# Two gates summed over partitions as two fp32r products each, and the gating moved by two head steps, in an eight-core adaLN block

## The chip, the cores and the metric

The kernel runs on the 8 NeuronCores of one Trainium2 chip. Every core runs the same program on its own part of the data and none waits for another. The metric is the device time in microseconds of the slowest core.

## The reference, cut to what matters

One adaLN transformer block, in float32. Batch 4, sequence 256, width 512, 32 heads of 128.

```
mod = silu(c) @ wmod                     # c is 4x512, wmod 512x(6*512)
sa, ca, ga, sb, cb, gb = mod
ga = sign(ga) * max(|ga|, 0.25)          # the same for gb; sign is +1 at zero
h  = layernorm(x) * (1 + ca) + sa
x  = x + ga * attention(h)               # q, k RMS-normalised over all 4096 columns, + bo
h  = layernorm(x) * (1 + cb) + sb
x  = x + gb * (h @ W.T + bias + lora(h))
```

Of the six vectors of 512 numbers, `ga` and `gb` are the two gates. Near zero they jump from -0.25 to +0.25, so their sign has to come from a product of full precision.

## The kernel before, in words

A core owns 128 query rows of one batch element, and computes keys and values for all 256. The first half of the span projects queries and keys, head pair by head pair. The second half, from about 105 us on, is a loop over the 32 heads, `for n in range(H)`, written out by hand once for each engine; an iteration is called step n here. Order within an engine is program order, and the engines meet only at semaphores.

In step n TensorE issues, in this order: the two transposes of the probabilities of head n+1 (L886), the scores of head n+3 (L874), the products for value chunk n+6 as six fp32r matmuls of 512 columns (L848; only up to n = 25, where the 32 chunks end), the weighing of the values of head n (L896), and the output projection of head n-1 (L904, fp32, 512 columns). VectorE in step n does the row maxima of head n+3 (L618, L621), the low half of value chunk n+7 (L566), where n+6 ends a group of four chunks (n = 1, 5, 9, ..., 25) a copy of one half of the group from PSUM (L632), the normalising of head n+3 (L626, L628), and then whatever of the modulation falls in that step. ScalarE copies the transposed probabilities of head n+1 (L401), makes the high half of chunk n+8 (L352), the exponential of head n+3 (L395, which needs VectorE's maxima), in the same steps as above the other half of the copy (L390), and the copy of head n's output (L407), without which TensorE cannot weigh the values of head n+1.

The four late modulation vectors (two gates GA, GB, then shift SB and scale CB) are threaded into these steps by constants. `MOD_STEP[m]` is the step in which ScalarE multiplies the first quarter of vector m's weights by silu(c) (`weigh_first`, L413); in the three steps behind it VectorE adds the other quarters (`weigh_mod2`, L639). What results is `mod_acc[:, m]`, 128 partitions by 512 float32, which is to be summed over the partitions. For a gate, `sum_gate` (L920) does that at the end of TensorE's step `GATE_STEP[m]` with one matmul of a 128x128 block of ones against the 512 columns, so that every partition receives the row. It goes into a PSUM bank that the transposes use in turn. One step later VectorE reads it twice (`gate_sign`, L645 and L647, ahead of the copy of the value group and the normalising) and finishes the gate with `gate_size` (L653, behind the normalising). The transposes of head `GATE_STEP[m]+3`, issued in step `GATE_STEP[m]+2`, wait for these two reads. For SB and CB, `mod2_columns` (L926) issues four products of 128 columns at the end of step `MOD2_STEP`, and VectorE's `modulation2` (L695), last in its step `MOD2_STEP+1`, reads the result; the transposes of head `MOD2_STEP+3` wait for it.

Once the gates are there, VectorE multiplies them into what they scale: `gate_bo`, `add_x` and `gate_bias` in steps `BO_STEP`, +1 and +2, the four blocks of the feed-forward weights (`gate_ffn`, L672) from `FFN_STEP` on, and `gate_lora` (L676) behind them. `gate_wo` (L681) gates the last three blocks of the output weights from step 28 on. The weights of the vectors are loaded by SyncE in its own loop over n: `MOD_LOAD` says in which step which 1 MB load is issued.

Of the kernel before, what the change touches and what calls it, by code (L numbers as in the profile page):

```python
# [6 lines left out]
F32 = mybir.dt.float32  # L7
F32R = mybir.dt.float32r
ACT = mybir.ActivationFunctionType

NCORES = 8
B, S, D = 4, 256, 512
H, HD = 32, 128
INNER = H * HD
P = 128
KT = D // P
# [28 lines left out]
L_GA, L_GB, L_SB, L_CB = range(4)  # L45
# [3 lines left out]
PIECES = [slice(0, D // 2), slice(D // 2, 3 * D // 4), slice(3 * D // 4, D)]  # L49

WHOLE_HI = 5
MOD_LOAD = {2: 1, 6: 2, 9: 3}
STAGE = [0, 1, 0, 2]
MOD_STEP = [1, 6, 11, 14]
GATE_STEP = [step + KT for step in MOD_STEP[:2]]
MOD2_STEP = [step + KT for step in MOD_STEP[2:]]
BO_STEP = 18
FFN_STEP = 21
GATED_WO = H - 3
STREAM_ORDER = [(j, p) for p in range(PAIRS - 1) for j in "qk"] + [("k", PAIRS - 1), ("q", PAIRS - 1)]  # L60
SLOT = {item: i % RAW for i, item in enumerate(STREAM_ORDER)}
# [5 lines left out]
def after(eng, sem, n):  # L67
    if n > 0:
        eng.wait_ge(sem, n)


def adaln_block(nc, x, c_col, wmod_early, wmod_late, wk, wq, wv, wo, vecs, rows, w_ffn, lora_a_t, lora_b_t, lora_w, out):
    ctx = ExitStack()
    with ctx:
        def sb(name, shape, dt=F32):
            return ctx.enter_context(nc.sbuf_tensor(name, shape, dt))

        def sem(name):
            return ctx.enter_context(nc.semaphore(name))
# [16 lines left out]
        rk = sb("rk", [P, S])  # L96
        ident = sb("ident", [P, P])
        ones = sb("ones", [P, P])
        vec = sb("vec", [P, 5, H])
        gain = sb("gain", [P, H])  # L100
        c_sb = sb("c_sb", [P, KT])
# [27 lines left out]
        ffn = w_raw[:, KT * D:2 * KT * D].rearrange("p (k o) -> p k o", k=KT)  # L129
        lora_a = w_raw[:, 2 * KT * D:(2 * KT + 1) * D].rearrange("p (k r) -> p k r", k=KT)  # L130
        lora_b = w_raw[:, (2 * KT + 1) * D:(2 * KT + 2) * D]
        xn = early[:, 0:2 * D].rearrange("p (t d) -> p t d", t=TT)
        acc_k, acc_q = early[:, 2 * D:3 * D], early[:, 3 * D:4 * D]
        mod_stage = [mod_w2] + [v[:, g:g + 2].rearrange("p g t w -> p (g t) w") for g in (4, 6)]
        mod_acc = early[:, :].rearrange("p (m d) -> p m d", m=4)
# [19 lines left out]
        o_last = bank[1]  # L155
        gate_place = [t_bank[(step + 1) % 2][:, :] for step in GATE_STEP]
        mod2_place = [t_bank[(step + 1) % 2] for step in MOD2_STEP]
# [26 lines left out]
        s_mm, max_done, negmax_done, exp_done, inv_done, prob_ready = (  # L184
            sem("s_mm"), sem("max_done"), sem("negmax_done"), sem("exp_done"), sem("inv_done"), sem("prob_ready"))
        t_mm, pT_copied, pv_mm, o_ready = sem("t_mm"), sem("pT_copied"), sem("pv_mm"), sem("o_ready")
        mod2_first = sem("mod2_first")
        mod2_weighed, gate_mm, gate_part, gate_read, gate_ready, mod2_mm, mod2_ready = (
            sem("mod2_weighed"), sem("gate_mm"), sem("gate_part"), sem("gate_read"), sem("gate_ready"), sem("mod2_mm"), sem("mod2_ready"))
        bo_gated, x_bo_ready, gb_bias_ready, ffn_gated = sem("bo_gated"), sem("x_bo_ready"), sem("gb_bias_ready"), sem("ffn_gated")  # L190
# [23 lines left out]
        def _(sp):  # L214
# [61 lines left out]
            for n in range(H):  # L276
                if n + WV_SLOTS + LEAD < CHUNKS:
                    load_wv(n + WV_SLOTS + LEAD)
                if n in MOD_LOAD:
                    load_mod2(MOD_LOAD[n])  # L280
                if n == 3 * HPG:
# [21 lines left out]
        def _(act):  # L303
            act.dma_start(vec[:, :, :], vecs).then_inc(small_in, 16)
            act.dma_start(lora_col[:, 0:1], lora_w).then_inc(small_in, 16)
            act.wait_ge(const_ready, 1)
            nc.scalar.activation(table[:, 0:1], ones[:, 0:1], ACT.Exp)
            act.wait_ge(c_in, 16)
            nc.scalar.activation(silu[:, 0], c_sb[:, :], ACT.Exp, scale=-1.0).then_inc(c_exp, 1)
            act.wait_ge(var_ready, 1)  # L310
# [93 lines left out]
            def copy_o(n):  # L404
# [2 lines left out]
                nc.scalar.activation(oT[:, n % 2], o_place(n), ACT.Identity,  # L407
                                     bias=vec[:, VEC_BV, n:n + 1]).then_inc(o_ready, 1)

            def weigh_first(m):  # L410

                act.wait_ge(mod2_in[m], 16)
                nc.scalar.activation(mod_acc[:, m], mod_stage[STAGE[m]][:, 0], ACT.Copy, scale=silu[:, 2, 0:1]).then_inc(mod2_first, 1)  # L413
# [9 lines left out]
            for n in range(H):  # L423
                if n + 1 < H:
                    copy_pT(n + 1)
                if n + WV_SLOTS < CHUNKS:
                    hi_wv(n + WV_SLOTS)
                if n + AHEAD < H:
                    exp(n + AHEAD)
                if (n + LEAD) % KT == KT - 1 and n + LEAD < CHUNKS:  # L430
                    copy_v((n + LEAD) // KT)
                copy_o(n)
                if n in MOD_STEP:
                    weigh_first(MOD_STEP.index(n))

            nc.scalar.activation(table[:, 3:4], ones[:, 0:1], ACT.Sqrt)

# [15 lines left out]
        def _(dve):  # L453
# [180 lines left out]
            def weigh_mod2(m, k):  # L634
                if k == 1:
                    dve.wait_ge(mod2_first, m + 1)
                else:
                    dve.wait_ge(mod2_weighed, (KT - 1) * m + k - 1)
                nc.vector.scalar_tensor_tensor(out=mod_acc[:, m], in0=mod_stage[STAGE[m]][:, k], scalar=silu[:, 2, k:k + 1],  # L639
                                               in1=mod_acc[:, m], op0=ALU.mult, op1=ALU.add).then_inc(mod2_weighed, 1)  # L640

            def gate_sign(m):

                dve.wait_ge(gate_mm, m + 1)
                nc.vector.tensor_scalar(gates[:, m], gate_place[m], 0.0, -0.5, ALU.is_ge, ALU.add).then_inc(gate_part, 1)  # L645
                dve.wait_ge(gate_part, m + 1)
                nc.vector.scalar_tensor_tensor(out=mod_acc[:, m], in0=gates[:, m], scalar=4.0, in1=gate_place[m],  # L647
                                               op0=ALU.mult, op1=ALU.mult).then_inc(gate_read, 1)

            def gate_size(m):  # L650

                dve.wait_ge(gate_read, m + 1)
                nc.vector.scalar_tensor_tensor(out=gates[:, m], in0=mod_acc[:, m], scalar=2 * LEAST_GATE, in1=gates[:, m],  # L653
                                               op0=ALU.max, op1=ALU.mult).then_inc(gate_ready, 1)
# [50 lines left out]
            for n in range(H):  # L705
                if n + AHEAD < H:
                    maxima(n + AHEAD)
                if n + LEAD + 1 < CHUNKS:
                    lo_wv(n + LEAD + 1)
                for m in (L_GA, L_GB):  # L710
                    if n == GATE_STEP[m] + 1:
                        gate_sign(m)
                if (n + LEAD) % KT == KT - 1 and n + LEAD < CHUNKS:
                    copy_v((n + LEAD) // KT)
                if n + AHEAD < H:
                    normalise(n + AHEAD)
                for m in range(4):
                    if MOD_STEP[m] < n < MOD_STEP[m] + KT:
                        weigh_mod2(m, n - MOD_STEP[m])
                for m in (L_GA, L_GB):  # L720
                    if n == GATE_STEP[m] + 1:
                        gate_size(m)
                if n == BO_STEP:
                    gate_bo()
                if n == BO_STEP + 1:
                    add_x()
                if n == BO_STEP + 2:
                    gate_bias()
                if FFN_STEP <= n < FFN_STEP + KT:
                    gate_ffn(n - FFN_STEP)  # L730
                if n == FFN_STEP + KT:
                    gate_lora()
                for m in range(2):
                    if n == MOD2_STEP[m] + 1:
                        modulation2(m)
                if GATED_WO <= n + 1 < H:
                    gate_wo(n + 1)
                if n == GATED_WO + 1:
                    gate_earlier()
# [29 lines left out]
        def _(pe):  # L769
            mm = nc.tensor.matmul  # L770
# [105 lines left out]
            def transposes(n):  # L876
                pe.wait_ge(prob_ready, n + 1)
                after(pe, pT_copied, n - 1)
                for m in (L_GA, L_GB):
                    if n == GATE_STEP[m] + 3:  # L880
                        pe.wait_ge(gate_read, m + 1)
# [33 lines left out]
                    last.then_inc(wo_mm, 1)  # L915

            def sum_gate(m):
                pe.wait_ge(mod2_weighed, (KT - 1) * (m + 1))
                pe.wait_ge(pT_copied, GATE_STEP[m] + 2)
                mm(gate_place[m], ones[:], mod_acc[:, m], start=True, stop=True).then_inc(gate_mm, 1)  # L920

            def mod2_columns(m):
                pe.wait_ge(mod2_weighed, (KT - 1) * (m + 1))
# [145 lines left out]
```

## Time and profile before

| | us |
|---|---|
| median of 3 runs | 223.45 |
| lowest and highest | 223.06, 224.51 |
| the profiled execution | 224.03 |
| its span on the slowest core | 222.2 |
| spans of the 8 cores | 219.2 to 222.2 |

| engine | busy us | share of the span | instructions |
|---|---|---|---|
| PE (matmuls) | 213.4 | 96% | 1348 |
| PEld (weight loads) | 182.6 | 82% | 1348 |
| VectorE (DVE) | 148.6 | 67% | 392 |
| ScalarE (ACT) | 113.2 | 51% | 257 |
| GpSimd (POOL) | 0.9 | 0% | 8 |

A busy time is a sum of instruction records. For TensorE the records overlap, so that a matmul's mean duration is not the time that it adds; the distance from one start to the next, or the chain of waits, which counts each stretch once, tells that. The granted TensorE clock is 0.999 to 1.000 of the full 2.4 GHz on all cores.

### The profile page before, as it was taken

How to read it: one execution, taken by the hardware profiler on the slowest of the kernel's cores; microseconds unless marked ns; L12 is line 12 of the kernel's file. 1: busy time of each engine (PE TensorE's matmuls, PEld its weight loads, DVE VectorE, ACT ScalarE, POOL GpSimd, SP SyncE). 2: the span in 40 equal slices, each digit the busy share in tenths (PEclk: the TensorE clock that was granted, in tenths of full speed). 3: DMA queues.
4: the chain of work that ended last, by engine and by line, in shares of the span. 5: the costliest groups of instructions: out<-in, count | busy, mean ns of one | idle time of the engine just before them, and what ended most of it. 6: DMA issues, size and time to landing. Idle time of an engine off the chain costs nothing.

```text
span 222.2 us, 3976 instructions; the slowest of 8 cores (219.2 to 222.2 us)
## 1 busy us (share of the span) xinstructions
PE 213.4 (96%) x1348; PEld 182.6 (82%) x1348; DVE 148.6 (67%) x392; ACT 113.2 (51%) x257; POOL 0.9 (0%) x8
## 2 busy tenths in 40 slices
PE   6797999999999999999999999999999999999985
PEld 6797999999999999997877677767767777776865
DVE  1676568693948888837676586777767667756551
ACT  5024434563434654626676575666747466556430
POOL 1000000000000000000000000000000000000000
PEclk9999999999999999999999999999999999999999
DMA  5999689899997793079138967997999532323101
GB/s 102 296 284 335 227 238 342 261 223 304 232 348 267 246 340 143 3 199 272 48 65 131 278 211 220 289 288 157 173 363 231 109 84 61 96 80 118 41 0 47
DMA packets 17011, 43.07 MB, mean 194 GB/s; under 512 B 2144, under 2 KB 2656, under 8 KB 16352
## 3 DMA queue, kind: packets, MB, share of 16 engines
q1 hardware_dynamic: 16704, 42.74, 66.8%
q8 instruction: 11, 0.18, 0.3%
q10 hardware_dynamic: 288, 0.08, 0.2%
q14 instruction: 8, 0.07, 0.1%
HBM read 42.55 MB, written 0.26 MB: 193 GB/s over the span
## 4 chain that ended last, share of the span: by engine, by line
PE 84%; DMA 6%; DVE 3%; ACT 2%; SPq 1%; issue 1%; DVEq 0%; ACTq 0%
PE bank L790 19%; PE bank L848 17%; PE bank L785 13%; PE bank L904 10%; PE bank L874 6%; DMA w_raw<-wq 6%; PE bank L896 6%; PE bank L886 3%; PE bank L998 2%; PE bank L816 2%; PE bank L937 1%; PE bank L911 1%; SPq L216 1%; PE bank L926 1%; PE bank L920 1%
## 5 line engine op out<-in xcount | busy, mean ns | idle before, releaser
L848 PE MATMUL bank<-w_hi,hcat 128*128 128x512 f32 x128 | 45.3, 435 | 0.4 <-DVE v L632 0.4
L790 PE MATMUL bank<-hcat,w_hi 128*128 128x256 f32 x240 | 44.8, 287 | 0.0
L790 PEld LDWEIGHTS bank<-hcat,w_hi 128*128 128x128 f32 x240 | 37.2, 191 | 0.0
L790 PE MATMUL bank<-hcat,w_lo 128*128 128x256 f32 x120 | 33.9, 283 | 0.0
L785 PE MATMUL bank<-h,w_raw 128*128 128x128 f32 x256 | 31.3, 275 | 1.2 <-DMA w_raw<-wq 1.2
L785 PEld LDWEIGHTS bank<-h,w_raw 128*128 128x128 f32 x256 | 30.1, 192 | 1.5 <-DMA w_raw<-wq 1.4
L904 PE MATMUL bank<-wo_raw,oT 128*128 128x512 f32 x58 | 29.7, 594 | 0.0
L848 PEld LDWEIGHTS bank<-w_hi,hcat 128*128 128x128 f32 x128 | 23.8, 189 | 5.2 <-DVE v L632 0.9
L618 DVE CUSTOM_DVE_ANT_0 work<-bank,rk 128x256 f32<-128x256 f32 x32 | 13.6, 424 | 20.8 <-PE bank L874 19.5
L848 PE MATMUL bank<-w_lo,hcat 128*128 128x512 f32 x64 | 25.2, 394 | 0.0
L401 ACT ACTIVATE work<-bank 128x256 f32<-128x256 f32 x32 | 12.3, 384 | 23.2 <-PE bank L886 23.1
L395 ACT ACTIVATE work<-work,negmax,rms 128x256 f32<-128x256 f32 x32 | 19.2, 600 | 8.7 <-DVE negmax L621 8.6
L790 PEld LDWEIGHTS bank<-hcat,w_lo 128*128 128x128 f32 x120 | 22.9, 191 | 0.0
L316 ACT ACTIVATE w_hi<-w_raw 128x1024 fp32r<-128x1024 f32 x14 | 14.8, 1058 | 15.2 <-issue 15.2
L566 DVE TENSOR_TENSOR w_lo<-wv_raw,w_hi 128x512 fp32r<-128x512 f32 x32 | 21.8, 685 | 0.3 <-ACT w_hi L352 0.3
L504 DVE TENSOR_TENSOR w_lo<-w_raw,w_hi 128x1024 fp32r<-128x1024 f32 x14 | 17.1, 1220 | 7.3 <-ACT w_hi L316 7.3
L886 PEld LDWEIGHTS bank<-ident,work 128*128 128x128 f32 x64 | 8.6, 141 | 15.8 <-issue 11.2
L896 PEld LDWEIGHTS bank<-work,v 128*128 128x128 f32 x128 | 18.9, 190 | 3.0 <-issue 0.7
L896 PE MATMUL bank<-work,v 128*128 128x128 f32 x128 | 19.5, 275 | 0.3 <-ACT oT L407 0.3
L352 ACT ACTIVATE w_hi<-wv_raw 128x512 fp32r<-128x512 f32 x32 | 19.5, 623 | 0.0
L874 PE MATMUL bank<-kT,qT 128*128 128x256 f32 x64 | 18.9, 380 | 0.0
L343 ACT ACTIVATE work<-kT 128x512 f32<-128x512 f32 x15 | 9.4, 628 | 16.4 <-DVE kT L542 16.4
(138 smaller groups left out, 277.3 us busy)
## 6 DMA issues: line engine op xcount, KB each, us to landing
w_raw<-wq SPq DMA_DIRECT2D x16, 512.0 KB, 6.6
wv_raw<-wv SPq DMA_DIRECT2D x32, 256.0 KB, 7.7
wo_raw<-wo SPq DMA_DIRECT2D x32, 256.0 KB, 4.5
w_raw<-wk SPq DMA_DIRECT2D x14, 512.0 KB, 7.4
wv_raw<-wmod_early SPq DMA_DIRECT2D x4, 512.0 KB, 9.0
w_raw<-wmod_late SPq DMA_DIRECT2D x2, 1024.0 KB, 8.0
v<-wmod_late SPq DMA_DIRECT2D x2, 1024.0 KB, 9.1
w_raw<-wk SPq DMA_DIRECT2D x4, 256.0 KB, 14.2
```

Of the source, the lines that this page charges most:

```text
L316: nc.scalar.activation(hi_pair[:, p % SPLIT], raw_pair[:, SLOT["k", p]], ACT.Copy).then_inc(w_hi_done, 2)
L352: nc.scalar.activation(hi_chunk[:, c % WV_SLOTS], raw_chunk[:, c % WV_SLOTS], ACT.Copy).then_inc(wv_hi, 1)
L395: nc.scalar.activation(prob[n % PROBS], scaled[n % 2], ACT.Exp, scale=rms[:, 4, 0:1], bias=negmax[:, n % 2:n % 2 + 1], accum_out=rowsum[:, ...
L504: nc.vector.tensor_tensor(lo_pair[:, p % SPLIT], raw_pair[:, SLOT["k", p]], hi_pair[:, p % SPLIT].bitcast(F32), ALU.subtract).then_inc(w_l ...
L566: nc.vector.tensor_tensor(lo_chunk[:, s], raw_chunk[:, s], hi_chunk[:, s].bitcast(F32), ALU.subtract).then_inc(wv_lo, 1)
L785: return mm(q_place(n), raw_pair[:, SLOT["q", n // 2], n % 2, k, :], h[:, k, 0:OWN], start=k == 0, stop=k == KT - 1)
L790: last = mm(k_place(n), lhs[:, s, n % 2, k, :], hcat[:, k, rhs], start=k == 0 and i == 0, stop=k == KT - 1 and i == 2)
L848: last = mm(v_bank[t][:, :], hcat[:, k, lhs], rhs[:, s], start=k == 0 and i == 0, stop=k == KT - 1 and i == 2)
L874: mm(s_bank[n % 2][:, 0:S], qT[:, n], kT[:, n], start=True, stop=True).then_inc(s_mm, 1)
L886: last = nc.tensor.transpose(t_bank[n % 2][:, k * P:(k + 1) * P], prob[n % PROBS][:, k * P:(k + 1) * P], ident[:])
L896: last = mm(o_place(n), v[:, n // HPG, k, n % HPG * HD:(n % HPG + 1) * HD], pT[n % 2][:, k, :], start=k == 0, stop=k == TT - 1)
L904: mm(sum_bank[:, :], oT[:, n % 2], wo_raw[:, n % WO_RAW], start=n == 0, stop=n == GATED_WO - 1).then_inc(wo_mm, 1)
```

## The change

Each gate's weighed row is split into two halves of the type fp32r, as the kernel already does with keys' and values' weights: ScalarE copies `mod_acc[:, m]` into `acc_hi` as fp32r, VectorE subtracts it from `mod_acc[:, m]` into `acc_lo`, and `sum_gate` sums both over the partitions with two fp32r matmuls of 512 columns that accumulate in the same bank, against a block of ones of the type fp32r that ScalarE makes at the start. The two operations come last in their engines' steps: `acc_high` two steps ahead of `GATE_STEP`, `acc_low` one step ahead of it. `GATE_STEP` is therefore five steps behind `MOD_STEP` and no longer four, and the constants are moved: GA is summed in step 6 (was 5), GB in step 12 (was 10), SB and CB in steps 17 and 20 (were 15 and 18). The gating of the attention bias starts in step 20 (was 18), of the feed-forward weights in step 23 (was 21), which ends in step 26, and `gate_lora` is in step 27 (was 25). The load of CB's weights is issued in SyncE's step 10 (was 9).

```diff
--- before.py
+++ after.py
@@ -49,13 +49,13 @@
 PIECES = [slice(0, D // 2), slice(D // 2, 3 * D // 4), slice(3 * D // 4, D)]
 
 WHOLE_HI = 5
-MOD_LOAD = {2: 1, 6: 2, 9: 3}
+MOD_LOAD = {2: 1, 6: 2, 10: 3}
 STAGE = [0, 1, 0, 2]
-MOD_STEP = [1, 6, 11, 14]
-GATE_STEP = [step + KT for step in MOD_STEP[:2]]
+MOD_STEP = [1, 7, 13, 16]
+GATE_STEP = [step + KT + 1 for step in MOD_STEP[:2]]
 MOD2_STEP = [step + KT for step in MOD_STEP[2:]]
-BO_STEP = 18
-FFN_STEP = 21
+BO_STEP = 20
+FFN_STEP = 23
 GATED_WO = H - 3
 STREAM_ORDER = [(j, p) for p in range(PAIRS - 1) for j in "qk"] + [("k", PAIRS - 1), ("q", PAIRS - 1)]
 SLOT = {item: i % RAW for i, item in enumerate(STREAM_ORDER)}
@@ -96,6 +96,8 @@
         rk = sb("rk", [P, S])
         ident = sb("ident", [P, P])
         ones = sb("ones", [P, P])
+        ones_r = sb("ones_r", [P, P], F32R)
+        acc_split = sb("acc_split", [P, 2, D], F32R)
         vec = sb("vec", [P, 5, H])
         gain = sb("gain", [P, H])
         c_sb = sb("c_sb", [P, KT])
@@ -129,6 +131,7 @@
         ffn = w_raw[:, KT * D:2 * KT * D].rearrange("p (k o) -> p k o", k=KT)
         lora_a = w_raw[:, 2 * KT * D:(2 * KT + 1) * D].rearrange("p (k r) -> p k r", k=KT)
         lora_b = w_raw[:, (2 * KT + 1) * D:(2 * KT + 2) * D]
+        acc_hi, acc_lo = acc_split[:, 0], acc_split[:, 1]
         xn = early[:, 0:2 * D].rearrange("p (t d) -> p t d", t=TT)
         acc_k, acc_q = early[:, 2 * D:3 * D], early[:, 3 * D:4 * D]
         mod_stage = [mod_w2] + [v[:, g:g + 2].rearrange("p g t w -> p (g t) w") for g in (4, 6)]
@@ -184,7 +187,7 @@
         s_mm, max_done, negmax_done, exp_done, inv_done, prob_ready = (
             sem("s_mm"), sem("max_done"), sem("negmax_done"), sem("exp_done"), sem("inv_done"), sem("prob_ready"))
         t_mm, pT_copied, pv_mm, o_ready = sem("t_mm"), sem("pT_copied"), sem("pv_mm"), sem("o_ready")
-        mod2_first = sem("mod2_first")
+        mod2_first, acc_hi_ready, acc_lo_ready = sem("mod2_first"), sem("acc_hi_ready"), sem("acc_lo_ready")
         mod2_weighed, gate_mm, gate_part, gate_read, gate_ready, mod2_mm, mod2_ready = (
             sem("mod2_weighed"), sem("gate_mm"), sem("gate_part"), sem("gate_read"), sem("gate_ready"), sem("mod2_mm"), sem("mod2_ready"))
         bo_gated, x_bo_ready, gb_bias_ready, ffn_gated = sem("bo_gated"), sem("x_bo_ready"), sem("gb_bias_ready"), sem("ffn_gated")
@@ -305,6 +308,7 @@
             act.dma_start(lora_col[:, 0:1], lora_w).then_inc(small_in, 16)
             act.wait_ge(const_ready, 1)
             nc.scalar.activation(table[:, 0:1], ones[:, 0:1], ACT.Exp)
+            nc.scalar.activation(ones_r[:, :], ones[:, :], ACT.Copy).then_inc(acc_hi_ready, 1)
             act.wait_ge(c_in, 16)
             nc.scalar.activation(silu[:, 0], c_sb[:, :], ACT.Exp, scale=-1.0).then_inc(c_exp, 1)
             act.wait_ge(var_ready, 1)
@@ -407,6 +411,11 @@
                 nc.scalar.activation(oT[:, n % 2], o_place(n), ACT.Identity,
                                      bias=vec[:, VEC_BV, n:n + 1]).then_inc(o_ready, 1)
 
+            def acc_high(m):
+                act.wait_ge(mod2_weighed, (KT - 1) * (m + 1))
+                after(act, gate_mm, m)
+                nc.scalar.activation(acc_hi, mod_acc[:, m], ACT.Copy).then_inc(acc_hi_ready, 1)
+
             def weigh_first(m):
 
                 act.wait_ge(mod2_in[m], 16)
@@ -432,6 +441,9 @@
                 copy_o(n)
                 if n in MOD_STEP:
                     weigh_first(MOD_STEP.index(n))
+                for m in (L_GA, L_GB):
+                    if n == GATE_STEP[m] - 2:
+                        acc_high(m)
 
             nc.scalar.activation(table[:, 3:4], ones[:, 0:1], ACT.Sqrt)
 
@@ -639,6 +651,10 @@
                 nc.vector.scalar_tensor_tensor(out=mod_acc[:, m], in0=mod_stage[STAGE[m]][:, k], scalar=silu[:, 2, k:k + 1],
                                                in1=mod_acc[:, m], op0=ALU.mult, op1=ALU.add).then_inc(mod2_weighed, 1)
 
+            def acc_low(m):
+                dve.wait_ge(acc_hi_ready, m + 2)
+                nc.vector.tensor_tensor(acc_lo, mod_acc[:, m], acc_hi.bitcast(F32), ALU.subtract).then_inc(acc_lo_ready, 1)
+
             def gate_sign(m):
 
                 dve.wait_ge(gate_mm, m + 1)
@@ -720,6 +736,9 @@
                 for m in (L_GA, L_GB):
                     if n == GATE_STEP[m] + 1:
                         gate_size(m)
+                for m in (L_GA, L_GB):
+                    if n == GATE_STEP[m] - 1:
+                        acc_low(m)
                 if n == BO_STEP:
                     gate_bo()
                 if n == BO_STEP + 1:
@@ -915,9 +934,11 @@
                     last.then_inc(wo_mm, 1)
 
             def sum_gate(m):
-                pe.wait_ge(mod2_weighed, (KT - 1) * (m + 1))
+
+                pe.wait_ge(acc_lo_ready, m + 1)
                 pe.wait_ge(pT_copied, GATE_STEP[m] + 2)
-                mm(gate_place[m], ones[:], mod_acc[:, m], start=True, stop=True).then_inc(gate_mm, 1)
+                mm(gate_place[m], ones_r[:], acc_hi, start=True, stop=False)
+                mm(gate_place[m], ones_r[:], acc_lo, start=False, stop=True).then_inc(gate_mm, 1)
 
             def mod2_columns(m):
                 pe.wait_ge(mod2_weighed, (KT - 1) * (m + 1))
```

## Rows read from the trace of the kernel before

**Rows 1.** The page: lines of parts 1, 5 and 6.

```profile
PE 213.4 (96%) x1348; PEld 182.6 (82%) x1348; DVE 148.6 (67%) x392; ACT 113.2 (51%) x257; POOL 0.9 (0%) x8
...
L785 PE MATMUL bank<-h,w_raw 128*128 128x128 f32 x256 | 31.3, 275 | 1.2 <-DMA w_raw<-wq 1.2
...
L848 PEld LDWEIGHTS bank<-w_hi,hcat 128*128 128x128 f32 x128 | 23.8, 189 | 5.2 <-DVE v L632 0.9
...
v<-wmod_late SPq DMA_DIRECT2D x2, 1024.0 KB, 9.1
```

**Rows 2.** The chain that ended last, steps 5 to 7: start us, us, what.

```profile
123.50 0.43 PE bank L874 x2
123.93 1.39 PE bank L848 x6
...
126.62 0.86 PE bank L920 x2
127.70 0.43 PE bank L874 x2
...
131.28 0.43 PE bank L874 x2
```

**Rows 3.** Groups of instructions by line, 105 to 206 us: what the split's operations cost.

```profile
L566 DVE TENSOR_TENSOR w_lo<-wv_raw,w_hi 128x512 fp32r<-128x512 f32 x26 | 17.8, 685 | 0.0
...
L352 ACT ACTIVATE w_hi<-wv_raw 128x512 fp32r<-128x512 f32 x25 | 15.6, 624 | 0.0
```

**Rows 4.** VectorE in order of time, step 6: start us, us, line, instruction.

```profile
128.17 0.43 DVE L618 CUSTOM_DVE_ANT_0 work<-bank,rk 128x256 f32<-128x256 f32 x1 [1.67 <-PE bank L874]
...
130.64 0.16 DVE L626 RECIPROCAL rowinv<-rowsum 128x1 f32<-128x1 f32 x1
...
131.10 0.69 DVE L653 SCALAR_TENSOR_TENSOR h<-early,h 128x512 f32<-128x512 f32 x1
131.75 0.42 DVE L618 CUSTOM_DVE_ANT_0 work<-bank,rk 128x256 f32<-128x256 f32 x1
```

**Rows 5.** VectorE in order of time, steps 17 and 19.

```profile
167.53 0.42 DVE L618 CUSTOM_DVE_ANT_0 work<-bank,rk 128x256 f32<-128x256 f32 x1 [1.03 <-PE bank L874]
...
169.98 0.75 DVE L639 SCALAR_TENSOR_TENSOR early<-v,silu,early 128x512 f32<-128x512 f32 x1
...
175.11 0.42 DVE L618 CUSTOM_DVE_ANT_0 work<-bank,rk 128x256 f32<-128x256 f32 x1 [1.70 <-PE bank L874]
...
176.96 0.69 DVE L663 TENSOR_TENSOR x_sb<-row_bc,x_sb 128x512 f32<-128x512 f32 x1
177.56 0.16 DVE L695 TENSOR_SCALAR mod<-bank 128x4 f32<-128x4 f32 x1
```

**Rows 6.** The chain that ended last, steps 19 and 20.

```profile
174.63 0.43 PE bank L874 x2
...
178.28 0.43 PE bank L874 x2
```

**Rows 7.** VectorE in order of time, steps 26 to 28.

```profile
200.18 0.16 DVE L626 RECIPROCAL rowinv<-rowsum 128x1 f32<-128x1 f32 x1 [0.76 <-ACT work L395]
...
200.75 0.42 DVE L618 CUSTOM_DVE_ANT_0 work<-bank,rk 128x256 f32<-128x256 f32 x1
...
202.14 0.16 DVE L626 RECIPROCAL rowinv<-rowsum 128x1 f32<-128x1 f32 x1 [0.76 <-ACT work L395]
...
202.78 0.42 DVE L618 CUSTOM_DVE_ANT_0 work<-bank,rk 128x256 f32<-128x256 f32 x1
```

**Rows 8.** ScalarE in order of time, steps 27 and 28.

```profile
202.01 0.35 ACT L407 ACTIVATE oT<-bank,vec 128x128 f32<-128x128 f32 x1
...
204.04 0.35 ACT L407 ACTIVATE oT<-bank,vec 128x128 f32<-128x128 f32 x1
```

**Rows 9.** TensorE in order of time, steps 28 and 29.

```profile
202.58 0.61 PE L896 MATMUL bank<-work,v 128*128 128x128 f32 x4
...
204.53 0.68 PE L896 MATMUL bank<-work,v 128*128 128x128 f32 x4 [0.27 <-ACT oT L407]
```

## The prediction, on record before the result

> **What bounds the kernel now.** I read the page first. TensorE is busy for 96% of the span, VectorE for 67%, ScalarE for 51% [rows 1]. Then I read the chain that ended last, in order of time, because mean durations of overlapping matmuls say little about what one of them adds. From 105 us on it is almost nothing but TensorE: in step 5 the scores start at 123.50, the six value products behind them take 1.39 us, and at the step's end stands the gate's sum, L920, 0.86 us in two passes [rows 2]. So the loop over heads is bound by TensorE, and a matmul shortened there shortens the span, unless TensorE then waits for somebody. A step without extras lasts 3.34 us: from scores to scores step 5 takes 127.70 - 123.50 = 4.20, less 0.86 for the gate. The step behind it takes 131.28 - 127.70 = 3.58 [rows 2]. The 0.24 us above 3.34 are the wait of its successor's transposes for VectorE's two reads of the gate.
>
> Then I asked where the other engines have no slack, since the change moves work on them. The same chain leaves TensorE in two sorts of places: behind each late modulation vector, and at the end of the loop, from step 26 on, where the value products are over and a step lasts only some 2 us. Those two places decide this case.
>
> **The sum over partitions, part by part.** Removed: two fp32 matmuls of 512 columns, 0.86 us each [rows 2]. Added: four fp32r matmuls of 512 columns. The row for such a one is the value products, 1.39 / 6 = 0.23 us each [rows 2], so a pair costs 0.46 and each gate saves 0.40: **-0.80 us** for both, all of it on the path. Bounds: from 0 (a pair as dear as the fp32 one) to 0.86 each if it vanished. I take 0.23, since these rows have the same type and width and also load new weights each time. Those weight loads are 0.189 us each and lie beside the running matmuls [rows 1]: six loads and six matmuls would otherwise not fit into 1.39 us.
>
> There is a rule that speaks against this. The Trainium skill, "TensorE: Matmul & The Clock Gate", Part 3, says that a weight load overlaps with matmuls in flight only if it goes to another group of rows of the array. By that rule every one of the four products would pay its load as well. By the rows it does not; rival C gives its price.
>
> **The two roundings.** `acc_high` costs ScalarE 0.62 and `acc_low` VectorE 0.69 us [rows 3], twice each. ScalarE's comes last in steps 4 and 10 and waits for VectorE's third weighing in that step; behind it queue the copy of the transposed probabilities, the high half of a value chunk and an exponential, which become up to some 0.4 us late. What they feed TensorE is wanted a step later, so nothing stops. VectorE's comes last in steps 5 and 11. Step 5 is the tighter one, as it also has a copy of a value group; VectorE was idle for 1.67 us behind it [rows 4]. Of that, 0.86 goes with the gate's sum, which has left this step, and 0.61 goes to the subtraction, so some 0.2 is left. Without that cover step 6's maxima would be some tenths late, and the probabilities from them are wanted two steps later. The low half is then ready at about 127.1 in the clock of before, some 3 us ahead of step 6's end, where TensorE waits for it. Cost **0**. The block of ones in fp32r costs ScalarE at most 0.35 us (a 128x128 activation, [rows 8]) at the start, ahead of silu. There the first query product waits 1.2 us for the load of its weights [rows 1], which covers it. Cost 0; uncovered 0.35.
>
> **The gates moved.** GA is summed in step 6 and read in step 7. VectorE's order there is that of step 6 before, so the wait of 0.24 stays. GB is read in step 13, which, unlike step 11, also has a copy of a value group. From the maxima to the end of both reads it takes 130.64 - 128.17 = 2.47 us [rows 4]. The copy stands behind the reads and adds 0.60 (from the maxima on, the last piece of work starts 169.98 - 167.53 = 2.45 later in a step with a copy and 176.96 - 175.11 = 1.85 in one without, [rows 5]). Then come the normalising (131.10 - 130.64 = 0.46) and `gate_size` with 0.65 [rows 4]. Together 4.18 us, where the next maxima are due 3.58 after the last. They are 0.60 late. Step 14 needs 1.85 + 0.75 = 2.60 of its 3.34, so the 0.60 is given back within that step. The copied bank is wanted by the value products of step 14, over 0.5 us behind the copy's end. Cost **0**; if not covered, 0.60 and up to 1.25 with `gate_size`.
>
> **SB and CB moved.** SB's columns are read in step 18, in company like that of step 16 before: no change. CB's are read in step 21. Before it was step 19: there the read starts at 177.56, 2.45 behind the maxima, as the last of VectorE's step [rows 5], and TensorE's next scores come 178.28 - 174.63 = 3.65 after the last, which is 0.31 over 3.34 [rows 6]. So TensorE already waits for this read. Step 21 has the copy of a value group as well, ahead of `add_x` and the read. Nothing takes it up, as the read is already late: **+0.60 us**, between 0 (if the copy falls into waits) and 0.69 (a whole operation of this width).
>
> **The gating of the feed-forward weights moved.** It ends in steps 26 and 27 and no longer in 24 and 25. Steps 26 and 27 are the short ones. At their end TensorE, VectorE and ScalarE hand the work round: the maxima of head n+3, then its exponential, then on the same queue the copy of head n's output, then TensorE's weighing of head n+1. Step 26 before: the normalising starts at 200.18 and the maxima of head 30 at 200.75, with a gap of 0.11 behind its 0.46 [rows 7]. With the 0.65 of `gate_ffn(3)` between them they start at 200.18 + 0.46 + 0.65 = 201.29, 0.54 late. The exponential and the copy of output 27 are then 0.54 late, 202.55 for 202.01 [rows 8]. TensorE's weighing of head 28 follows such a copy by 0.49 (204.53 - 204.04, [rows 8, 9]): 203.04 for 202.58 [rows 9], so 0.46 lost. In step 27 the normalising starts at 202.14 + 0.54 = 202.68, `gate_lora` at 203.14, and the maxima of head 31 at 203.79, where they were at 202.78 [rows 7]. These maxima are on the chain before: the weighing of head 29 already waits for the copy of output 28 behind them [rows 9]. So everything from there is 203.79 - 202.78 = 1.01 late. From there to the store the order is as before, and I count nothing as taken up. **+1.01 us**; at least 0.46 (if only the first slip counts) and at most 1.38 (two whole operations of 0.69).
>
> **Loads.** CB's load is issued one step later, but used two steps later; it takes 9.1 us [rows 1] and has six steps of over 3.3 us. `load_wv` and `load_wo` queued behind it have four steps or more in hand. Cost 0; gone, it would be ScalarE that waits.
>
> **The sum**: -0.80 + 0.60 + 1.01 = +0.81 us. It is made against the profiled execution, 222.2 us of span and 224.03 in all, so 223.0 and 224.84. That execution is 0.58 above the median of the three runs, 223.45; against the median the forecast is 223.45 + 0.81 = **224.3 us**, 0.4% slower. Its own range, with the bounds of the two collisions (0 to 0.69, 0.46 to 1.38), is -0.3 to +1.3, and the median of a few runs, which spread over 1.4 us, adds some 0.5 either way.
>
> **Rivals.**
> A. The end of the loop hides the two operations, and only the collision with CB costs: -0.80 + 0.60 = -0.20, 223.25 us, so not slower. For it: VectorE has idle time in these steps, before each normalising. Against: that idle time is a wait in an in-order queue, and the moved operations come behind it, directly ahead of maxima that start 0.11 behind them [rows 7].
> B. Both collisions are absorbed and only the shorter sums count: 222.65. For it: both are of 0.6 us in a loop where VectorE is a third idle. Against: TensorE already waits at both places [rows 6, 9].
> C. The pair of fp32r products pays its loads: 2 x (0.19 + 0.21) = 0.80 instead of 0.46 (512 columns at the full 2.4 GHz are 0.21 us), or the new type saves nothing and the change does not do what it says. Then the sum is +1.5, 225.0. Against: 1.39 us for six products with their loads [rows 2].
> D. Step 13: the copy behind the gate's reads ends so late that the value products of step 14 wait, and `gate_size` pushes step 14's maxima further, so that copy and `gate_size` show as 0.60 + 0.65 on top: 225.5. It decides from the point where the copy ends more than 0.5 us later than worked out. Against: the reckoning above; for: 4.18 us of work in a step of 3.58.
>
> **Chances**: forecast 0.62, A 0.12, B 0.09, C 0.07, D 0.06, and 0.04 for what I have not seen, on either side. The likeliest gives the time. The range reaches from 222.9 (A with the spread of a median, B mostly outside) to 225.4 (C, and the forecast with both bounds up; D outside). A measurement of this kernel can tell about 1%, 2.2 us, from no change. No case reaches that far alone: faster by more 0.02, within 0.94, slower by more 0.04 (D with the spread).
>
> **What would show it.** Right: L920 as fp32r, with 0.46 in the chain in steps 6 and 12; 0.24 behind each still there; from the scores of step 21 to those of step 22 some 4.25 us; VectorE with a 512-column product directly ahead of the maxima of heads 30 and 31, and TensorE waiting in steps 28 and 29 for ScalarE's copy of the output, with 1.0 us more than before from step 26 to the end. Wrong: no longer wait in step 22 (A or B for that part), weighings of steps 28 and 29 at their old distance from step 26 (A), 0.8 for the pair (C), or value products of step 14 that wait (D). The forecast fails as a whole if the new kernel comes out below 223.

## The result, and the profile after

The changed kernel takes 224.19 us (median of 22 runs), the kernel before 223.33 us beside it (22 runs). The ratio is 1.0036, with a 95% interval of 1.0019 to 1.0053: slower by 0.8 us (0.4 to 1.2). The forecast was 0.81 us. The ratio and its interval leave out one slow run of the changed kernel (253 us, with a granted clock of 0.82 on four of its cores) and two of the kernel before (254 us). On the page only small things have moved:

```profile
span 222.4 us, 3982 instructions; the slowest of 8 cores (219.9 to 222.4 us)
PE 212.9 (96%) x1348; PEld 182.3 (82%) x1348; DVE 149.3 (67%) x394; ACT 113.8 (51%) x260; POOL 0.9 (0%) x8
```

TensorE's busy time fell by 0.5 us and the span did not follow, so the page says only that the time went somewhere else. Where it went is seen by laying the steps side by side. The table has the distance from the scores of one step to those of the next, from the records of TensorE in order of time, as the median over the 8 cores. Steps that are not listed last 3.33 to 3.35 us in both kernels, but for step 0, 2.48 in both.

| steps | before | after | difference |
|---|---|---|---|
| sum of GA (5 before, 6 after) | 4.21 | 3.81 | -0.40 |
| behind it (6, 7) | 3.58 | 3.58 | 0 |
| sum of GB (10, 12) | 4.21 | 3.81 | -0.40 |
| behind it (11, 13) | 3.58 | 3.58 | 0 |
| columns of SB (15, 17), behind them (16, 18) | 4.24, 3.71 | 4.24, 3.70 | 0 |
| columns of CB (18, 20) | 4.22 | 4.22 | 0 |
| behind them (19, 21) | 3.64 | 4.23 | +0.59 |
| scores of step 26 to weighing of step 29 | 6.38 | 7.29 | +0.91 |

The rows add up to +0.70. That is the loop up to the weighing of step 29; what lies ahead of step 0 and behind that weighing comes in the section on the prediction. The chain that ended last in the changed kernel shows the same (start us, us, what; L893 are the scores, L867 the value products, L923 the projection, L915 the weighing):

```profile
178.90 0.89 PE bank L947 x8
180.01 0.43 PE bank L893 x2
180.44 1.40 PE bank L867 x6
181.86 0.69 DVE v L644
182.93 0.68 DVE x_sb L679
183.83 0.41 PE bank L905 x2
184.24 0.43 PE bank L893 x2
...
197.60 0.43 PE bank L893 x2
...
200.51 0.86 PE bank L923 x2
202.38 0.69 DVE w_raw L692
203.06 0.34 DVE work L630
203.75 0.33 issue
204.73 0.68 PE bank L915 x4
```

In step 21 the chain now leaves TensorE for the copy of the value group (L644) and `add_x` (L679) ahead of CB's read, and step 21 lasts 184.24 - 180.01 = 4.23 us. At the end of the loop it leaves TensorE for `gate_lora` (L692) and the maxima behind it (L630). Before, that part of the chain had no gating in it.

The two fp32r products in TensorE's own order of time, with the projection ahead of them and the transposes of the next step behind them:

```profile
128.88 0.59 PE L923 MATMUL bank<-wo_raw,oT 128*128 128x512 f32 x1
128.91 0.79 PE L940 MATMUL bank<-acc_split,ones_r 128*128 128x512 f32 x1
129.54 0.39 PE L941 MATMUL bank<-acc_split,ones_r 128*128 128x512 f32 x1
129.78 0.38 PE L905 MATMUL bank<-ident,work 128*128 128x128 f32 x2
```

The 0.79 is no price: that record begins while the last pass of the projection still runs. The price is seen where a chain passes through both products, in the version that reads first (e6 below), step 6:

```profile
128.29 0.86 PE bank L923 x2
129.15 0.23 PE bank L940
129.37 0.23 PE bank L941
129.60 0.22 PE bank L905 x2
```

0.46 us for the pair, where the fp32 sum took 0.86 [rows 2].

The end of the loop, VectorE in order of time in the changed kernel:

```profile
199.46 0.17 DVE L638 RECIPROCAL rowinv<-rowsum 128x1 f32<-128x1 f32 x1 [0.76 <-ACT work L399]
199.66 0.35 DVE L640 TENSOR_SCALAR work<-work,rowinv 128x256 f32<-128x256 f32 x1
199.93 0.69 DVE L688 TENSOR_TENSOR w_raw<-w_raw,h 128x512 f32<-128x512 f32 x1
200.53 0.42 DVE L630 CUSTOM_DVE_ANT_0 work<-bank,rk 128x256 f32<-128x256 f32 x1
...
201.91 0.16 DVE L638 RECIPROCAL rowinv<-rowsum 128x1 f32<-128x1 f32 x1 [0.76 <-ACT work L399]
...
202.38 0.69 DVE L692 TENSOR_TENSOR w_raw<-w_raw,h 128x512 f32<-128x512 f32 x1
202.98 0.42 DVE L630 CUSTOM_DVE_ANT_0 work<-bank,rk 128x256 f32<-128x256 f32 x1
```

From the normalising of step 26 to the maxima of head 31 it takes 202.98 - 199.46 = 3.52 us, where it took 202.78 - 200.18 = 2.60 [rows 7]. The whole 0.92 is the two gating operations, L688 and L692, which stand directly ahead of maxima. They add 0.60 us each, 1.20 together; the other 0.28 fell into gaps that stood ahead of these two maxima before (e5 below). The 0.76 us in brackets are VectorE's wait for the exponential. That idle time is as long as before and lies ahead of the normalising, where the gating operations behind it in the queue cannot use it.

### The profile page after: what moved, and what is told of

Same layout as the page of the kernel before. It is cut to its first block, busy times and chain, and to the rows that moved or that the text cites. A ratio compares the mean times of both kernels' runs of the same rounds, so it can differ in the third digit from the quotient of the medians.

```text
span 222.4 us, 3982 instructions; the slowest of 8 cores (219.9 to 222.4 us)
## 1 busy us (share of the span) xinstructions
PE 212.9 (96%) x1348; PEld 182.3 (82%) x1348; DVE 149.3 (67%) x394; ACT 113.8 (51%) x260; POOL 0.9 (0%) x8
## 4 chain that ended last, share of the span: by engine, by line
PE 77%; DMA 9%; DVE 5%; issue 3%; ACT 3%; SPq 1%; DVEq 0%; ACTq 0%
PE bank L867 17%; PE bank L809 16%; PE bank L804 10%; PE bank L923 10%; PE bank L893 6%; PE bank L915 6%; DMA wv_raw<-wmod_early 5%; PE bank L905 3%; DMA w_raw<-wk 3%; PE bank L1019 2%; PE bank L835 2%; PE bank L958 1%; PE bank L930 1%; PE bank L947 1%; DVE work L630 1%
## 5 line engine op out<-in xcount | busy, mean ns | idle before, releaser
L867 PE MATMUL bank<-w_hi,hcat 128*128 128x512 f32 x128 | 45.3, 434 | 0.4 <-DVE v L644 0.4
L923 PE MATMUL bank<-wo_raw,oT 128*128 128x512 f32 x58 | 29.7, 594 | 0.0
L867 PEld LDWEIGHTS bank<-w_hi,hcat 128*128 128x128 f32 x128 | 23.8, 189 | 5.2 <-DVE v L644 0.9
L630 DVE CUSTOM_DVE_ANT_0 work<-bank,rk 128x256 f32<-128x256 f32 x32 | 13.5, 423 | 20.4 <-PE bank L893 19.6
L867 PE MATMUL bank<-w_lo,hcat 128*128 128x512 f32 x64 | 25.2, 394 | 0.0
L915 PEld LDWEIGHTS bank<-work,v 128*128 128x128 f32 x128 | 18.9, 190 | 4.0 <-issue 1.7
L578 DVE TENSOR_TENSOR w_lo<-wv_raw,w_hi 128x512 fp32r<-128x512 f32 x32 | 21.8, 684 | 0.3 <-ACT w_hi L356 0.3
L915 PE MATMUL bank<-work,v 128*128 128x128 f32 x128 | 19.6, 276 | 0.9 <-ACT oT L411 0.9
L893 PE MATMUL bank<-kT,qT 128*128 128x256 f32 x64 | 18.9, 380 | 0.0
```

The costliest lines, as they stand in the source:

```text
L578: nc.vector.tensor_tensor(lo_chunk[:, s], raw_chunk[:, s], hi_chunk[:, s].bitcast(F32), ALU.subtract).then_inc(wv_lo, 1)
L630: nc.vector.tensor_tensor_reduce(scaled[i], s_bank[i][:, 0:S], rk[:, :], 1.0, LOWEST, ALU.mult, ALU.max, rowmax[:, i:i + 1]).then_inc(max_ ...
L867: last = mm(v_bank[t][:, :], hcat[:, k, lhs], rhs[:, s], start=k == 0 and i == 0, stop=k == KT - 1 and i == 2)
L893: mm(s_bank[n % 2][:, 0:S], qT[:, n], kT[:, n], start=True, stop=True).then_inc(s_mm, 1)
L915: last = mm(o_place(n), v[:, n // HPG, k, n % HPG * HD:(n % HPG + 1) * HD], pT[n % 2][:, k, :], start=k == 0, stop=k == TT - 1)
L923: mm(sum_bank[:, :], oT[:, n % 2], wo_raw[:, n % WO_RAW], start=n == 0, stop=n == GATED_WO - 1).then_inc(wo_mm, 1)
```

## The experiments

All expectations and ratios have the kernel before as the base. The edits are shown against the changed kernel, but for e4, which is shown against the kernel before. Where the expectations give the stretch at the end of the loop as 6.2 and 7.1 us, that is by the chain (198.32 to 204.53 before, 197.60 to 204.73 after); by the records, medians over the cores, the same stretch is 6.38 and 7.29, and the measured values below are by the records.

**e1_ffn21**: the gating of the feed-forward weights back where it was.

```diff
-FFN_STEP = 23
+FFN_STEP = 21
```

> The changed kernel with FFN_STEP back at 21, everything else as changed. Theory: the two gating operations in steps 26 and 27 delay the maxima of heads 30 and 31, which costs 0.9 to 1.0 us; without them the time falls to about 0.2 us below the kernel before (ratio 0.999), and from the scores of step 26 to the weighing of step 29 it is 6.2 us again instead of 7.1. Rival A (the end of the loop hides them): the time stays at +0.8 us (1.0036) and that stretch at 7.1 us or wherever something else puts it.

The stretch at the end is 6.38 us, as before the change: the 0.91 us there are these two operations. The time missed what I expected: 1.0015 (0.9982 to 1.0049), and the steps say why. Step 21 became 4.83 us, 0.60 more than in the changed kernel. Its chain:

```profile
181.98 0.69 DVE v L644
182.68 0.08 DVE rowinv L638
...
183.05 0.68 DVE x_sb L679
183.73 0.60 DVE w_raw L688
184.34 0.08 DVE mod L711
184.42 0.14 issue
184.55 0.41 PE bank L905 x2
```

Moved back, `gate_ffn(0)` (L688) falls into step 21 ahead of CB's read, the third operation of 0.60 us in front of it. My expectation had left that operation out. It gives a test of the second collision by dose, which I had not planned: step 19 of the kernel before, with no extra operation ahead of the read, lasts 0.30 us more than a plain step, step 21 with one 0.89, and with two 1.49.

**e2_cb_early**: CB's read ahead of everything else that is late in step 21.

```diff
+                if n == MOD2_STEP[1] + 1:
+                    modulation2(1)
                 if (n + LEAD) % KT == KT - 1 and n + LEAD < CHUNKS:
                     copy_v((n + LEAD) // KT)
...
-                for m in range(2):
-                    if n == MOD2_STEP[m] + 1:
-                        modulation2(m)
+                if n == MOD2_STEP[0] + 1:
+                    modulation2(0)
```

> The changed kernel with VectorE's read of CB's columns taken ahead of the copy of the value group, the normalising and add_x in step 21. Theory: TensorE's wait behind step 21 is for this read and for nothing else, so the whole 0.9 us goes (0.6 that the move added and 0.3 that was there before), step 21 lasts 3.34 us, and the time is +0.8 - 0.9 = -0.1 us against the kernel before. Rival: something else in step 21 is late too (the normalising of head 24, or the copied bank), then step 21 keeps 0.3 us or more above 3.34.

Step 21 lasts 3.34 us, a plain step; the end stays at 7.29. The ratio is 0.9966 (0.9929 to 1.0004), so the time alone does not tell this version from the kernel before; the step does. The wait behind step 21 was for this read alone, all 0.89 us of it, with the same work in VectorE's step.

**e3_split_only**: the split with the positions of the kernel before.

```diff
-MOD_LOAD = {2: 1, 6: 2, 10: 3}
+MOD_LOAD = {2: 1, 6: 2, 9: 3}
-MOD_STEP = [1, 7, 13, 16]
+MOD_STEP = [1, 6, 11, 14]
-BO_STEP = 20
-FFN_STEP = 23
+BO_STEP = 18
+FFN_STEP = 21
```

> The split alone: the changed kernel with the load of CB, MOD_STEP, BO_STEP and FFN_STEP as before, so that GA is summed in step 6, GB in step 11, SB and CB in 15 and 18. Theory: -0.80 us against the kernel before (ratio 0.9964), a step with a gate 3.80 us instead of 4.20, no new wait from the two roundings. Rival: the roundings, now in steps 4, 5, 9 and 10 with copies of value groups in 5 and 9, make VectorE or ScalarE late and some tenths come back as waits behind steps 6 or 11.

The ratio is 0.9959 (0.9925 to 0.9993). The gates' steps last 3.81 us each, those behind them 3.58, the end 6.38, and every other step what it lasted before. From the scores of step 0 to those of step 26 it is 89.86 us, where the kernel before has 90.66: the 0.80. No roundings show, although ScalarE's for GB now stands in step 9 beside a copy of a value group.

**e4_moves_only**: the fp32 sums, at the positions of the changed kernel.

```diff
-MOD_LOAD = {2: 1, 6: 2, 9: 3}
+MOD_LOAD = {2: 1, 6: 2, 10: 3}
-MOD_STEP = [1, 6, 11, 14]
-GATE_STEP = [step + KT for step in MOD_STEP[:2]]
+MOD_STEP = [1, 7, 13, 16]
+GATE_STEP = [step + KT + 1 for step in MOD_STEP[:2]]
-BO_STEP = 18
-FFN_STEP = 21
+BO_STEP = 20
+FFN_STEP = 23
```

> The moves alone: the kernel before with the constants of the changed one (GATE_STEP five behind MOD_STEP), its fp32 sums kept. Theory: +0.60 for CB's read and +0.92 to 1.01 for the end of the loop, so +1.5 to +1.6 us (ratio 1.007). Rival B (the moves cost nothing and the loss comes from the split, by its roundings or its waits): ratio 1.000.

The ratio is 1.0051 (1.0018 to 1.0084). Steps 6 and 12 last 4.21 us, step 21 4.23, the end 7.28. By the steps that is 0.62 + 0.90 = 1.52 us (ratio 1.0068), inside the interval. With e3 this splits the change in two: one half wins 0.8, the other loses 1.5.

**e5_ffn22**: one gating operation in the short steps instead of two.

```diff
-FFN_STEP = 23
+FFN_STEP = 22
```

> The changed kernel with FFN_STEP 22, so that of the gating of the feed-forward and lora weights only gate_lora falls into the short steps, into step 26. Theory: head 30's maxima are 0.54 late, the weighing of step 28 0.46, but the maxima of head 31 only some 0.4; the stretch from the scores of step 26 to the weighing of step 29 is 6.2 + 0.4 = 6.6 us, between the 6.2 with FFN_STEP 21 and the 7.1 with 23, and the time +0.2 us against the kernel before. Rival: any operation in the short steps costs its whole 0.69, or only the one in step 27 costs anything (6.2).

The end takes 6.68 us, 0.30 more than with none and 0.61 less than with two; the ratio is 1.0008 (0.9989 to 1.0028). The first operation costs half of its 0.60 us and the second all of it. Maxima that follow the normalising without a gap start 0.47 us behind it (201.24 to 201.71 in this run). In the kernel before it was 0.57 in step 26 and 0.64 in step 27 [rows 7]: gaps of 0.10 and 0.17, which the first operation fills. The 0.4 I expected was 0.1 too much.

**e6_reads_first**: the split at the old positions (the constants as in e3), and every read of a sum directly behind the maxima of its step.

```diff
                 if n + AHEAD < H:
                     maxima(n + AHEAD)
-                if n + LEAD + 1 < CHUNKS:
-                    lo_wv(n + LEAD + 1)
                 for m in (L_GA, L_GB):
                     if n == GATE_STEP[m] + 1:
                         gate_sign(m)
+                for m in range(2):
+                    if n == MOD2_STEP[m] + 1:
+                        modulation2(m)
+                if n + LEAD + 1 < CHUNKS:
+                    lo_wv(n + LEAD + 1)
...
-                for m in range(2):
-                    if n == MOD2_STEP[m] + 1:
-                        modulation2(m)
```

> The split alone, with the constants of the kernel before, and all of VectorE's reads of the four sums (gate_sign for GA and GB, modulation2 for SB and CB) directly behind the maxima of their step instead of behind the low half of a value chunk or last. Theory: the 0.24 behind each gate and the 0.33 and 0.31 behind SB and CB go, 1.1 us in all on top of the 0.80 of the split: -1.9 us against the kernel before (ratio 0.9915). Rival: the low half of a chunk, now up to 1.4 us later, makes the next step's value products wait, or a later wait takes the place of the ones removed; then it stays near the split alone.

The ratio is 0.9922 (0.9891 to 0.9953), 1.7 us less than before. All four steps behind a sum last 3.34 us, as plain ones. From step 0 to step 26 it is 88.74 us, 1.92 less than before and 1.12 less than with the split alone. VectorE in step 7 of this version:

```profile
130.29 0.42 DVE L630 CUSTOM_DVE_ANT_0 work<-bank,rk 128x256 f32<-128x256 f32 x1 [1.86 <-PE bank L893]
...
130.84 0.69 DVE L661 TENSOR_SCALAR h<-bank 128x512 f32<-128x512 f32 x1
131.56 0.69 DVE L663 SCALAR_TENSOR_TENSOR early<-h,bank 128x512 f32<-128x512 f32 x1
132.16 0.69 DVE L578 TENSOR_TENSOR w_lo<-wv_raw,w_hi 128x512 fp32r<-128x512 f32 x1
```

Both reads of the gate are over at 132.2, ahead of the transposes that want the bank; the low half of the chunk (L578) is 1.3 us later and nobody waits for it.

**e7_fill_idle, e7_again**: the changed kernel with its two gating operations still in steps 26 and 27, but ahead of the normalising.

```diff
+                if n == FFN_STEP + KT - 1:
+                    gate_ffn(n - FFN_STEP)
+                if n == FFN_STEP + KT:
+                    gate_lora()
                 if n + AHEAD < H:
                     normalise(n + AHEAD)
...
-                if FFN_STEP <= n < FFN_STEP + KT:
+                if FFN_STEP <= n < FFN_STEP + KT - 1:
                     gate_ffn(n - FFN_STEP)
-                if n == FFN_STEP + KT:
-                    gate_lora()
```

> The changed kernel with the two gating operations still in steps 26 and 27, but each directly ahead of the normalising of its step instead of behind it, where VectorE idles 0.76 us for the exponential. Theory: it is the place in the queue and not the amount of work that costs; 0.60 us of work fit into 0.76 of idle, the stretch from the scores of step 26 to the weighing of step 29 is 6.38 us as in the kernel before (7.29 in the changed one), and the time is 0.8 - 0.9 = -0.1 us against the kernel before (ratio 0.999). Rival: the amount of work in the short steps costs; then it stays at 7.0 us or more.

> The same kernel as e7_fill_idle, since its first runs fell, with the kernel before beside it, on cores whose granted clock was 0.94 to 0.96 and whose times spread over 3 us. Theory, at full clock: 6.38 us from the scores of step 26 to the weighing of step 29 and a ratio of 0.999 to the kernel before. Rival: the ratio of 1.013 of the first runs belongs to the kernel; then some step of the loop is longer than in the changed kernel at full clock too.

The first runs fell on a chip with granted clocks of 0.93 to 0.97, on which the kernel before took 231.13 us. The ratio there is 1.0134 (1.0058 to 1.0209), which misses what I expected; the times spread over 5 us, and why this version did worse on that chip was not found out. At full clock the ratio is 1.0014 (0.9988 to 1.0041), so the 1.0134 is not what this kernel does at full clock. In both profiles the stretch at the end is back at 6.38 us. At full clock every other step lasts what it does in the changed kernel, so the steps up to the weighing of step 29 give 0.9991, just inside the interval. The time alone does not show the 0.9 us: the changed kernel stands at 1.0036 (1.0019 to 1.0053), and the two intervals overlap. VectorE in steps 26 and 27 at full clock:

```profile
199.10 0.69 DVE L688 TENSOR_TENSOR w_raw<-w_raw,h 128x512 f32<-128x512 f32 x1
199.94 0.16 DVE L638 RECIPROCAL rowinv<-rowsum 128x1 f32<-128x1 f32 x1
...
200.51 0.42 DVE L630 CUSTOM_DVE_ANT_0 work<-bank,rk 128x256 f32<-128x256 f32 x1
...
201.06 0.69 DVE L692 TENSOR_TENSOR w_raw<-w_raw,h 128x512 f32<-128x512 f32 x1
201.91 0.16 DVE L638 RECIPROCAL rowinv<-rowsum 128x1 f32<-128x1 f32 x1 [0.16 <-ACT work L399]
```

The gating operation fills the time in which VectorE waited 0.76 us for the exponential; of that wait 0.16 is left. In this stretch the two operations cost nothing once they stand in front of the wait instead of behind it: the place decides, not the amount.

**e8_end_order, e8_again, e6_again**: e6 with two changes of order in the last steps.

```diff
-                if n + AHEAD < H:
+                if n + AHEAD < H and n + LEAD < CHUNKS:
                     exp(n + AHEAD)
...
                 copy_o(n)
+                if n + AHEAD < H and n + LEAD >= CHUNKS:
+                    exp(n + AHEAD)
...
-                if GATED_WO <= n + 1 < H:
-                    gate_wo(n + 1)
                 if n == GATED_WO + 1:
                     gate_earlier()
-            attention_part()
+                    attention_part()
+                if GATED_WO <= n + 1 < H:
+                    gate_wo(n + 1)
```

> The version with the split alone and VectorE's reads first, and two changes of order in the last steps: from step 26 on ScalarE copies the output of head n ahead of the exponential of head n+3, and VectorE does the gating and adding of the earlier heads' sum ahead of the gating of the last block of output weights. Theory: the wait of the weighing of step 29 for the copy behind the exponential goes, so the stretch from the scores of step 26 to the weighing of step 29 falls from 6.38 to 5.9 us, and the time from -1.8 to -2.2 us against the kernel before (ratio 0.990). Rival: the normalising of head 31 or the landing of the last block of output weights takes the wait's place, and it stays at 0.992.

> The same kernel as e8_end_order, for the same reason. Theory, at full clock: 5.87 us in that stretch, as in the first profile, and a ratio of 0.990. Rival: what is won there is waited for behind it (the last block of output weights, or the sum's gating), and the ratio is that of e6, 0.992.

> The same kernel as e6_reads_first, beside the two others on the same chip, to compare e8 with it. Theory: ratio 0.992, and 0.5 us more than e8. Rival: no difference from e8.

The first run of e8 shared that chip, too (0.9983, 0.9940 to 1.0026). At full clock e8 stands at 0.9903 (0.9873 to 0.9933) and e6 at 0.9927 (0.9896 to 0.9957). The stretch at the end is 5.87 us in both profiles of e8 and 6.37 in e6. The intervals overlap, so the 0.5 us between the two are shown by the steps, not by the times. The two changes were not run one by one. By their places, ScalarE's copy ahead of the exponential acts in the stretch, and VectorE's new order behind it: from the weighing of step 29 to the end of the span it is 17.59 us in e8 and 17.91 in e6. Both beat the kernel before; e8 is the fastest here, by 2.2 us (1.5 to 2.8).

## Why the prediction was right, and which of its terms were off

- *The sum over partitions*: forecast -0.80; the steps give -0.40 twice, and e3 alone 0.80 between step 0 and step 26. A pair costs 0.46, as taken from the value products. Rival C, in which each product pays its weight load, had it at 0.80; the chain of e6 has 129.15 to 129.60 for the pair with both loads, so C is out. The Trainium skill, "TensorE: Matmul & The Clock Gate", Part 3, says that a weight load overlaps with matmuls in flight only if it goes to another group of rows. Here all loads and products use the same 128 rows, and the 0.46 does not agree with that.
- *The two roundings*: forecast 0. In the changed kernel VectorE still idles 0.21 us behind the subtraction of step 5, the 0.2 worked out; ScalarE waited 0.9 us in all for VectorE's third weighings, and no step grew. The block of ones in fp32r puts silu's exponential off by 0.21 us (its start is at 3.27 us for 3.06, medians over the cores), and this is covered, as forecast: the first query product starts between 16.00 and 16.56 us in the five other kernels with the block, at 16.15 in the changed one, and at 15.98 and 16.44 in the two without it (the kernel before and e4).
- *The gates moved*: forecast that 0.24 stays. 3.58 in steps 7 and 13. VectorE's maxima of step 14 come 4.13 us behind those of step 13 (worked out as 4.18), which stopped nobody: step 14 lasts 3.35, and rival D is out.
- *CB moved*: forecast +0.60, step 21 at 4.25; measured +0.59, 4.23. e2 shows that the read is the cause.
- *The gating of the feed-forward weights moved*: forecast +1.01, measured 0.91 in the stretch. What was mis-sized is the length of a gating operation ahead of maxima. I took 0.65 from `gate_size` [rows 4], behind which the maxima waited a moment for their scores. Where nothing is waited for it is 0.60 (200.53 - 199.93). Twice 0.05 is the 0.10.
- *Behind the stretch*: forecast that nothing is taken up from there to the store. This step missed: 0.2 us of the 0.91 are taken up. From the weighing of step 29 to the end of the span it is 17.86 us before and 17.66 after, medians over the cores. It is 17.64 and 17.69 in e4 and e2, which also have the long stretch, and 17.84 to 17.99 in the runs at full clock with a stretch of 6.38 or, in e5, 6.68 us (e8 has another order there). In the kernel before, on its slowest core, TensorE waited there for VectorE, and VectorE for the landing of the last block of output weights:

```profile
206.65 0.69 DVE L681 TENSOR_TENSOR wo_raw<-wo_raw,h 128x512 f32<-128x512 f32 x1 [0.73 <-DMA wo_raw<-wo]
208.72 0.73 PEld L932 LDWEIGHTS bank<-wv_raw,ident 128*128 128x128 f32 x4 [0.21 <-DVE wv_raw L690]
```

  In the changed kernel everything ahead of it comes later. On its slowest core VectorE waits less for the same landing, and TensorE no longer waits for VectorE:

```profile
206.37 0.69 DVE L697 TENSOR_TENSOR wo_raw<-wo_raw,h 128x512 f32<-128x512 f32 x1 [0.25 <-DMA wo_raw<-wo]
208.73 0.84 PEld L953 LDWEIGHTS bank<-wv_raw,ident 128*128 128x128 f32 x4
```

- *The sum*: from step 0 on, the traces give -0.80 + 0.59 + 0.91 - 0.20 = +0.50 us. The times give 0.80 with 0.4 either way, which holds both this and the forecast. The start of the loop is another 0.35 later in the changed kernel's profile, 105.52 us for 105.17. But it varies that much from profile to profile (105.17 to 105.86 in those at full clock up to e6's first), and e4, without the block of ones in fp32r, has 105.56. Whether any of the 0.35 is due to the change stays open. So it is the terms that bear the forecast out, while its agreement with the measured time to 0.01 us is luck: the end of the loop was taken as 0.3 too dear, 0.10 in the length of an operation and 0.20 in what is taken up.

Rivals A and B fell at the end of the loop (7.29) and in step 21 (4.23). What speaks for A, VectorE's idle time, is real: e7 uses it. It only could not be used from behind.

## What to carry to other kernels

The gain on the bounding engine came whole here (0.80 us in e3); what undid it were the moves that made room for it. Before moving an operation by two steps, look in the new step for what else is there on the same in-order queue, and whether another engine already waits for the last thing in it: an operation of 0.6 us that meets such a wait costs its full length, less any gap that stood there (0.59 and 0.60 in step 21, 0.30 for the first at the end of the loop). Work that nobody waits for goes in front of a wait of its own engine, and a read that frees something for the bounding engine goes first in its step; that order was worth more here (1.1 us) than the cheaper products (0.8 us).

## What I had not expected of the hardware

The kernel before took 231.13 us on one chip, where all its cores had granted clocks from 0.94 to 0.97 in most runs, and 223.3 to 224.3 us on those where it was 0.99 to 1.00. Most of the loss lay ahead of the loop. In e7's profile on the slower chip the loop starts at 111.18 us, for 105.72 at full clock, with a granted clock of 0.90 to 0.93 up to there. From step 0 to step 26 it takes 92.45 us for 90.46, at 0.97, and a few steps make up that difference (step 17 lasts 4.75 for 4.24). In the stretch at the end of the loop the granted clock was 1.00 on every core, and it took its usual 6.38 us. So a stretch of some us can be compared across chips where whole times cannot, once its own granted clock has been read.
